# Squared norms of queries and keys from a Gram matrix of the weights, summed on VectorE (layer-1 mixing)

## The chip, the cores and the metric

One core of one Trainium2 chip runs the whole program in one launch. The metric is the device time of that launch in microseconds; less is better. TensorE is PE in the rows, VectorE is DVE, ScalarE is ACT, GpSimd is POOL and the queue that issues plain DMAs is SP.

## The reference, cut to what matters

The program is a graph network of two layers on 3125 nodes with 256 features. The change lies in the mixing block of layer 1, whose inputs are the layer-normalised rows `xn` (3125 x 256):

```
scale = KD ** (-0.25)                        # 8 heads, KD = 256
q = (einsum('bsd,dhk->bshk', xn, Wq) + bq) * scale
k = (einsum('bsd,dhk->bshk', xn, Wk) + bk) * scale
v =  einsum('bsd,dhk->bshk', xn, Wv) + bv
def _phi(x, proj):                           # proj is 256 x 256
    u  = einsum('bshd,md->bshm', x, proj)
    sq = 0.5 * sum(square(x), axis=-1, keepdims=True)
    return exp(u - sq) / sqrt(M) + 1e-6
phi_q, phi_k = _phi(q, proj), _phi(k, proj)
kv   = einsum('bshm,bshk->bhmk', phi_k, v)
z    = einsum('bshm,bhm->bsh', phi_q, phi_k.sum(axis=1))
attn = einsum('bshm,bhmk->bshk', phi_q, kv) / z[..., None]
out  = einsum('bshk,hkd->bsd', attn, Wo) + bo
```

Beside it stands the graph attention over 53,248 padded edges, whose query, key and value rows are gathered by index. Both blocks read the same `xn`.

## The kernel before, in words

**The stage.** `stage_layer1_mix` does the mixing on TensorE and ScalarE and, beside it, the edges of the graph attention on GpSimd (gathers) and VectorE (arithmetic, class `Edges1`). Its engines run four instruction streams written out by hand; nothing is moved by a scheduler, and semaphores tie the streams together.

**Slots.** The stream is cut into 400 slots: 8 heads of 50 slots (`HEAD`), the first 25 for the key tiles and the next 25 for the query tiles (`T` = 25 tiles of `P` = 125 nodes). In slot g:
- TensorE first makes `ZU` (`kernels`, L2104). Two matmuls of 512 columns, one for each half of the 256 input features, give for 125 nodes the projected row itself (columns 0 to 255, called Z) and its product with `proj` (columns 256 to 511, called U). `ZU` has three banks, so slot g waits until the features of slot g-3 are made. The trace shows each float32 matmul as two passes, so four `ZU` passes a slot.
- ScalarE (`features`, L2206 to L2216) squares Z with a running sum, negates the sum into `nb`, and makes `PHI` as the exponential of U plus `nb`.
- TensorE then adds a key tile to `AP` (`key_sums`, L2115, `SUMS` = 2 slots late), or turns a query tile (`turn`, L2125, 3 slots late) and multiplies it out (`outputs`, L2147, 6 slots late).
- VectorE adds each output to `ACC` (`add`, L2281 to L2287, 7 slots late). `UP` has two banks, so `outputs` of a slot waits for the `add` of the slot before.

**Weights.** `M` holds per head and kind (queries, keys) a 256 x 512 matrix: the weights in columns 0 to 255 and weights times `proj` in the rest. It is prepared in place: TensorE turns the raw weights (L2066, slots 5, 11 and 17), VectorE writes `WT` (L2270 to L2274, `turned_weights`), TensorE multiplies by `PJ` (L2077) and turns `WT` back (L2081, slots 8 and 14), and ScalarE copies both to `M` (L2196, L2197, `keep_products`). Biases ride in the last feature (`UNIT`), which is held at one.

**The edges.** The 416 columns of edges are taken 8 at a time (`STEPS1` = 52 steps n). For each step GpSimd issues 8 gathers of query rows (L1842, two buffers) and 8 of key-and-value rows (L1849, three buffers, one of them in `X`). It waits before the queries of step n until VectorE has reduced step n-2 (`q_used`, L1883), and before the keys and values until the carried row of step n-2 is added (`carried`, L1907) and step n-3 is stored (SP, L1855). VectorE works each step in six pieces (`piece`): 0 the product of queries and keys (L1880), 1 its reduction to scores (L1883), 2 the two scans (L1891 to L1897), 3 the weighting of the value rows (L1902, behind an exponential that ScalarE makes, L1923), 4 and 5 the running sums (L1907 to L1917). A fixed rule places them, four pieces in five slots, from slot 8 on:

```
def piece_at(slot):
    return max(0, min(STEPS1 * PIECES1, (slot - 8) * 4 // 5))
...
                for g in range(TILES + ADD):
                    if query(g - ADD) is not None:
                        add(query(g - ADD))
...
                    for e in range(piece_at(g), piece_at(g + 1)):
                        edges.piece(v, e)
```

VectorE waits in piece 0 for the gathers, and in piece 3 for ScalarE's exponential, which stands in ScalarE's stream behind `features` of the same slot.

## Time and profile before

| | us |
|---|---|
| median of 3 runs | 3395.55 (3389.21 to 3395.92) |
| the profiled execution | 3399.17 |
| its span in the trace | 3397.4 |
| this stage's slots, first `ZU` to last `add` | 1320.7 to 2541.9 of the span |
| busy in the span: PE, DVE, ACT, POOL | 2586.6, 1872.7, 1103.2, 1809.3 |

Busy time is what an engine spent in instructions of its own; the wait rows say how long an engine stood still and what released it. A row of the trace names the line of the kernel, the engine, the operation, and the tiles written and read. Times in a timeline count from the start of the span. "issue" as a releaser means that nothing in the profile was waited for.

### The profile page before, as it was taken

The page shows a single profiled execution, that of the slowest core. Times are in us where ns is not written, and L with a number is a line of the kernel's source. Part 1 is how long each engine was busy: PE and PEld are TensorE (multiplying, and loading weights), DVE is VectorE, ACT ScalarE, POOL GpSimd, SP SyncE. Part 2 cuts the span into 40 slices and gives each one's busy share as a digit, 9 for nine tenths or more (in the row PEclk, how much of TensorE's full clock was granted, in tenths as well). Part 3 has the DMA queues.
Part 4 walks back from the last instruction along what each step waited for, and adds up shares of the span by engine and source line. Part 5 has one row for each costly group of instructions (what it writes and reads, how often), then busy time and mean ns, then how long its engine had stood idle before and what let it go on. Part 6 is the DMA issues. An engine that isn't in the chain of part 4 may idle for free. (4 is left out here: it accounts for less than half of the span.)

```text
span 3397.4 us, 38590 instructions
## 1 busy us (share of the span) xinstructions
PE 2586.6 (76%) x10245; PEld 1549.9 (46%) x10245; DVE 1872.7 (55%) x3687; ACT 1103.2 (32%) x3046; POOL 1809.3 (53%) x1711
## 2 busy tenths in 40 slices
PE   1854546897379586999989999899983687674993
PEld 0321212333257344565655556565653576452662
DVE  4448876786675302667665757576664686310001
ACT  0310001442032232545444444444440366331220
POOL 0248886776420105677777777777743542104323
PEclk8975556887589798999999999999995799787997
DMA  2224544666200125566666666666643000104554
GB/s 87 76 87 150 166 158 139 202 200 198 67 19 0 47 96 146 186 191 202 183 199 202 184 198 187 193 185 197 186 131 101 17 1 1 64 7 154 183 181 131
DMA packets 213929, 450.35 MB, mean 133 GB/s; under 512 B 47586, under 2 KB 131643, under 8 KB 209162
## 3 DMA queue, kind: packets, MB, share of 16 engines
q0 software_dynamic: 94720, 276.02, 28.2%
q1 hardware_dynamic: 114878, 168.26, 14.5%
q10 hardware_dynamic: 4160, 4.10, 0.4%
q8 instruction: 70, 1.15, 0.1%
q14 instruction: 101, 0.83, 0.1%
HBM read 304.83 MB, written 143.32 MB: 132 GB/s over the span
## 5 line engine op out<-in xcount | busy, mean ns | idle before, releaser
L2104 PE MATMUL ZU<-M,XNT 128*125 128x512 f32 x1600 | 760.3, 599 | 1.2 <-ACT M L2197 1.2
L397 POOL DMA_INDIRECT G<-support,SRC x416 | 482.6, 1160 | 196.9 <-issue 112.1
L2104 PEld LDWEIGHTS ZU<-M,XNT 128*125 128x125 f32 x1600 | 298.5, 189 | 224.8 <-issue 202.6
L1849 POOL DMA_INDIRECT kv<-keys_and_values,SRC x272 | 309.8, 1139 | 82.9 <-issue 82.9
L2211 ACT ACTIVATE squares<-ZU 125x256 f32<-125x256 f32 x400 | 153.3, 383 | 539.8 <-PE ZU L2104 539.7
L1842 POOL DMA_INDIRECT X<-queries,DST x208 | 230.9, 1110 | 111.8 <-issue 62.7
L1842 POOL DMA_INDIRECT q<-queries,DST x208 | 239.2, 1150 | 68.8 <-issue 63.1
L420 DVE SCALAR_TENSOR_TENSOR G<-G,SAME 128x256 f32<-128x256 f32 x416 | 202.0, 486 | 104.1 <-DMA G<-support,SRC 73.4
L2147 PE MATMUL UP<-KO,PQT 128*125 128x257 f32 x800 | 215.0, 392 | 50.5 <-DVE ACC L2287 50.2
L665 PE MATMUL PS<-PHIBUF,QKV 125*32 125x512 f32 x400 | 91.6, 1006 | 186.9 <-DVEq L369 186.9
L2115 PE MATMUL AP<-PHI,XN 125*128 125x256 f32 x800 | 205.7, 379 | 0.0
L2216 ACT ACTIVATE PHI<-ZU,nb 125x256 f32<-125x256 f32 x400 | 189.3, 473 | 28.6 <-issue 1.6
L2115 PEld LDWEIGHTS AP<-PHI,XN 125*128 125x128 f32 x800 | 150.9, 189 | 103.9 <-issue 92.6
L1849 POOL DMA_INDIRECT X<-keys_and_values,SRC x144 | 161.5, 1122 | 51.2 <-issue 43.3
L2147 PEld LDWEIGHTS UP<-KO,PQT 128*125 128x125 f32 x800 | 139.5, 192 | 70.6 <-issue 55.7
L1610 DVE TENSOR_TENSOR Y<-YP,BE 125x256 f32<-125x256 f32 x32 | 13.6, 425 | 279.3 <-PE YP L1587 279.3
L804 ACT ACTIVATE PHIBUF<-PS 128x500 f32<-128x500 f32 (+1 forms) x224 | 103.3, 549 | 142.6 <-PE PS L716 141.7
L1006 PE MATMUL PT<-IDENT,XS 125*128 125x125 f32 x150 | 43.6, 397 | 107.2 <-DVE XS L977 98.9
L789 ACT ACTIVATE nsd<-nrm 125x32 f32<-125x32 f32 (+2 forms) x12 | 2.8, 236 | 376.3 <-DVE nrm L507 376.3
L368 DVE TENSOR_TENSOR PHIBUF<-KEYBUF 125x2176 f32<-125x2176 f32 x50 | 121.3, 2425 | 5.8
L1576 PE MATMUL HP<-XT,W 128*128 128x500 f32 x256 | 111.3, 593 | 6.0 <-issue 4.7
L1587 PE MATMUL YP<-WE,HT 128*125 128x256 f32 x512 | 112.6, 381 | 3.4 <-issue 2.6
(420 smaller groups left out, 5009.1 us busy)
## 6 DMA issues: line engine op xcount, KB each, us to landing
running_sums<-G SPq DMA_DIRECT2D x104, 512.0 KB, 3.2
running_sums<-kv SPq DMA_DIRECT2D x34, 1088.0 KB, 5.6
running_sums<-X SPq DMA_DIRECT2D x18, 1088.0 KB
G<-support,SRC POOLq DMA_INDIRECT x416
keys_and_values<-OUT SPq DMA_DIRECT2D x25, 253.9 KB
kv<-keys_and_values,SRC POOLq DMA_INDIRECT x272, 3.8
rows_by_expert<-zeros SPq DMA_DIRECT2D x8, 500.0 KB
XR<-rows_by_expert SPq DMA_DIRECT2D x8, 500.0 KB
```

Of the source, the lines that this page charges most:

```text
L368: v.tensor_tensor(PHI[:].rearrange("p h (o i) -> p h o i", i=DH), once, shifted, ALU.mult)
L397: self.nc.gpsimd.indirect_dma_start(out=self.G[:, t, :], out_offset=None, in_=self.table, in_offset=bass.IndirectOffsetOnAxis(ap=self.k.SR ...
L420: v.scalar_tensor_tensor(G[:, t, :], G[:, (t - 1) % CW, :], k.SAME[:, bass.ds(n * CW + t, 1)], G[:, t, :], ALU.mult, ALU.add)
L1576: ins = nc.tensor.matmul(HP[:, c % 3, 0:SP_COLS], r.W1[:, kc, c, :], XT[:, kc, :, :], start=(kc == 0), stop=(kc == KC - 1))
L1587: ins = nc.tensor.matmul(YP[:, b % 2, 0:D], HT[:, c, b * P:b * P + P], WE[:, b, c * D:(c + 1) * D], start=(c == 0), stop=(c == HC - 1))
L1842: gather(out=self.Q[n % 2][:, t, :], out_offset=None, in_=k.queries, in_offset=bass.IndirectOffsetOnAxis(ap=k.DST[:, edge:edge + 1], axis= ...
L1849: gather(out=self.KV[n % 3][:, t, :], out_offset=None, in_=k.keyval, in_offset=bass.IndirectOffsetOnAxis(ap=k.SRC[:, edge:edge + 1], axis= ...
L2104: ins = nc.tensor.matmul(ZU[0:P, g % 3, :], XNT[:, c, n * P:n * P + P], M[g // T % 3][:, c, :], start=(c == 0), stop=(c == KC - 1))
L2115: ins = nc.tensor.matmul(AP[:, c, :], XN[:, n, c * 128:c * 128 + 128], PHI[g % 4][:], start=False, stop=False, skip_group_check=True)
L2147: ins = nc.tensor.matmul(UP[0:P, q % 2, 0:D + 1], PQT[q % 4][:, r, :], KO[:, r, :], start=(r == 0), stop=(r == 1))
L2211: nc.scalar.activation(squares[:], ZU[0:P, g % 3, 0:KD], ACT.Square, scale=QSCALE * 0.5 ** 0.5, accum_out=sq[:, b:b + 1])
L2216: nc.scalar.activation(PHI[b][:], ZU[0:P, g % 3, KD:512], ACT.Exp, bias=nb[:, b:b + 1]).then_inc(phi_ready, 1)
```

## The change

Before, a squared norm was the sum of the squares of Z. The change writes it as a quadratic form of the input row, x G x', with G the Gram matrix of the weights over their 256 output features.

- **TensorE, preparation** (L2081; L2080 after): the four transposes that turned `WT` back are replaced by four matmuls of `WT` with itself: the upper left block and the one right of it (256 columns, two matmuls) and the lower right block (128 columns, two matmuls).
- **ScalarE, preparation**: the second copy to `M` becomes three of 128 x 128; the block right of the diagonal is doubled, and the one below it is neither made nor read.
- **TensorE, each slot** (`kernels`): the second of the two `ZU` matmuls has 384 columns in place of 512.
- **ScalarE, each slot** (`features`): the square with its running sum and the negation go, with the two drains between them; what is left is the exponential, which now waits for VectorE.
- **VectorE, each slot** (`norms`, new): one `tensor_tensor_reduce` multiplies the first 256 columns of `ZU` by the row tile of `XN`, scales, and sums into `nb`. It stands first in the slot, ahead of `add` and of the pieces, and waits for `ZU` of this slot.
- **Distances**: key sums stand three slots late in place of two, and `A_KEEP` and `KO_MADE` one slot later.

```diff
@@ -1978,8 +1978,7 @@
         AT = s.sb("AT", [128, KC, KD])
         PHI = [s.sb(f"PHI{b}", [P, KD]) for b in range(4)]
         PQT = [s.sb(f"PQT{b}", [128, 2, P]) for b in range(4)]
-        squares = s.sb("squares", [P, KD])
-        sq = s.sb("sq", [P, 4])
+        squares = s.sb("squares", [P, 4, KD])
         nb = s.sb("nb", [P, 4])
         rz = s.sb("rz", [P, 2])
         last_row = s.sb("last_row", [128, KC])
@@ -1993,14 +1992,14 @@
         raw_loaded = {m: sem("loaded_" + m) for m in "qkvo"}
         w_turned, wt_ready, prod_ready, m_ready, vo_ready = (
             sem(x) for x in ("w_turned", "wt_ready", "prod_ready", "m_ready", "vo_ready"))
-        zu_ready, phi_ready, phi_used = sem("zu_ready"), sem("phi_ready"), sem("phi_used")
+        zu_ready, nb_ready, phi_ready, phi_used = sem("zu_ready"), sem("nb_ready"), sem("phi_ready"), sem("phi_used")
         a_zeroed, at_ready, ko_ready, ko_kept = (sem(x) for x in ("a_zeroed", "at_ready", "ko_ready", "ko_kept"))
         pqt_ready, o_ready, up_free = sem("pqt_ready"), sem("o_ready"), sem("up_free")
         edges = Edges1(k, s)
 
-        SUMS, TURN, OUT, ADD = 2, 3, 6, 7
+        SUMS, TURN, OUT, ADD = 3, 3, 6, 7
         Q_TURN, Q_PROD, K_TURN, K_PROD, V_TURN, V_PROD = 5, 8, 11, 14, 17, 20
-        A_KEEP, KO_MADE, KO_KEPT = T + 1, T + 3, T + 4
+        A_KEEP, KO_MADE, KO_KEPT = T + 2, T + 4, T + 4
 
 
         def preps(m, h):
@@ -2078,8 +2077,8 @@
                                              start=(kc == 0), stop=(kc == KC - 1))
                     for c in range(KC):
                         for kc in range(KC):
-                            ins = nc.tensor.transpose(UP[:, 1, c * KD + kc * 128:c * KD + kc * 128 + 128],
-                                                      WT[:, kc, c * 128:c * 128 + 128], k.IDENT[:])
+                            ins = nc.tensor.matmul(UP[:, 1, c * KD:(c + 1) * KD - c * 128], WT[:, kc, c * 128:c * 128 + 128],
+                                                   WT[:, kc, c * 128:D], start=(kc == 0), stop=(kc == KC - 1))
                     ins.then_inc(prod_ready, 1)
 
                 def values_out(h):
@@ -2101,8 +2100,9 @@
                         pe.wait_ge(phi_ready, g - 2)
                     n = g % T
                     for c in range(KC):
-                        ins = nc.tensor.matmul(ZU[0:P, g % 3, :], XNT[:, c, n * P:n * P + P], M[g // T % 3][:, c, :],
-                                               start=(c == 0), stop=(c == KC - 1))
+                        ins = nc.tensor.matmul(ZU[0:P, g % 3, c * 128:512], XNT[:, c, n * P:n * P + P],
+                                               M[g // T % 3][:, c, c * 128:512], start=(c == 0), stop=(c == KC - 1),
+                                               skip_group_check=True)
                     ins.then_inc(zu_ready, 1)
 
                 def key_sums(g):
@@ -2194,8 +2194,10 @@
                 def keep_products(m, h, j):
                     act.wait_ge(prod_ready, preps(m, h))
                     nc.scalar.activation(M[j % 3][:, :, KD:512], UP[:, 0, :].rearrange("p (c m) -> p c m", c=KC), ACT.Copy)
-                    nc.scalar.activation(M[j % 3][:, :, 0:KD], UP[:, 1, :].rearrange("p (c m) -> p c m", c=KC), ACT.Copy
-                                         ).then_inc(m_ready, 1)
+                    nc.scalar.activation(M[j % 3][:, 0, 128:KD], UP[:, 1, 128:KD], ACT.Copy, scale=2.0)
+                    for c in range(KC):
+                        ins = nc.scalar.activation(M[j % 3][:, c, c * 128:c * 128 + 128], UP[:, 1, c * KD:c * KD + 128], ACT.Copy)
+                    ins.then_inc(m_ready, 1)
 
                 def keep_values(h):
                     act.wait_ge(prod_ready, preps("v", h))
@@ -2204,15 +2206,10 @@
 
                 def features(g):
 
-                    act.wait_ge(zu_ready, g + 1)
+                    act.wait_ge(nb_ready, g + 1)
                     if g >= 4:
                         act.wait_ge(phi_used, g - 3)
                     b = g % 4
-                    nc.scalar.activation(squares[:], ZU[0:P, g % 3, 0:KD], ACT.Square, scale=QSCALE * 0.5 ** 0.5,
-                                         accum_out=sq[:, b:b + 1])
-                    act.drain()
-                    nc.scalar.activation(nb[:, b:b + 1], sq[:, b:b + 1], ACT.Copy, scale=-1.0)
-                    act.drain()
                     nc.scalar.activation(PHI[b][:], ZU[0:P, g % 3, KD:512], ACT.Exp, bias=nb[:, b:b + 1]).then_inc(phi_ready, 1)
 
                 def keep_turned(g, q):
@@ -2274,6 +2271,14 @@
                     v.tensor_copy(WT[:, :, UNIT], bias[:, "qkv".index(m), h, :])
                     v.drain().then_inc(wt_ready, 1)
 
+                def norms(g):
+
+                    v.wait_ge(zu_ready, g + 1)
+                    if g >= 4:
+                        v.wait_ge(phi_ready, g - 3)
+                    v.tensor_tensor_reduce(squares[:, g % 4, :], ZU[0:P, g % 3, 0:KD], XN[:, g % T, :], -0.5 * QSCALE ** 2, 0.0,
+                                           ALU.mult, ALU.add, nb[:, g % 4:g % 4 + 1]).then_inc(nb_ready, 1)
+
                 def add(q):
                     h, n = q // T, q % T
                     z = rz[:, q % 2:q % 2 + 1]
@@ -2304,6 +2309,8 @@
                 turned_weights("k", 0)
                 for g in range(TILES + ADD):
                     h, i = g // HEAD, g % HEAD
+                    if g < TILES:
+                        norms(g)
                     if query(g - ADD) is not None:
                         add(query(g - ADD))
                     if g < TILES:
```

What this makes of the streams is seen in three places. The first is VectorE at slots 7 to 10 of the stage, where the pieces of the edges begin (`WT` is the turned weights, `X` the first gather buffer, `scores` the products' sums). Before:

```order
L2270 COPY last_row<-TP 128x2
L2272 TENSOR_TENSOR WT<-TP,last_row 128x512
L2274 COPY WT<-bias 128x2
L1880 TENSOR_TENSOR X<-X 128x2048
L1883 TENSOR_REDUCE scores<-X 128x8x8
L1885 TENSOR_SCALAR scores<-maxima,SAME 128x8
L1886 COPY mask<-SAME 128x8x8
```

With the change:

```order
L2279 ISA squares,nb<-ZU,XN 125x256
L2279 ISA nb 125x1
L1880 TENSOR_TENSOR X<-X 128x2048
L2279 ISA squares,nb<-ZU,XN 125x256
L2279 ISA nb 125x1
L1883 TENSOR_REDUCE scores<-X 128x8x8
L1885 TENSOR_SCALAR scores<-maxima,SAME 128x8
L1886 COPY mask<-SAME 128x8x8
L2279 ISA squares,nb<-ZU,XN 125x256
```

Nothing stood before between VectorE's weights of slot 6 and its first pieces; now each slot has a pair of instructions, the sum of products and the read of its accumulator, and the first of the pair waits for TensorE.

The second place is TensorE at the stage's first slots (`AP` takes the key sums). Before:

```order
L2081 MATMUL UP<-IDENT,WT 128x128 x4
L2104 MATMUL ZU<-M_264,XNT 125x512 x6
L2115 MATMUL AP<-PHI_270,XN 128x256 x2
L2104 MATMUL ZU<-M_264,XNT 125x512 x2
L2115 MATMUL AP<-PHI_271,XN 128x256 x2
```

With the change:

```order
L2080 MATMUL UP<-WT 128x256 x2
L2080 MATMUL UP<-WT 128x128 x2
L2103 MATMUL ZU<-M_264,XNT 125x512
L2103 MATMUL ZU<-M_264,XNT 125x384
L2103 MATMUL ZU<-M_264,XNT 125x512
L2103 MATMUL ZU<-M_264,XNT 125x384
L2103 MATMUL ZU<-M_264,XNT 125x512
L2103 MATMUL ZU<-M_264,XNT 125x384
L2103 MATMUL ZU<-M_264,XNT 125x512
L2103 MATMUL ZU<-M_264,XNT 125x384
L2115 MATMUL AP<-PHI_270,XN 128x256 x2
```

The first key sum stands behind four pairs of `ZU` matmuls, where it stood behind three, and every second one of a pair is narrower.

The third place is ScalarE around the copies of slot 8. Before:

```order
L2216 ACTIVATE PHI_270<-ZU,nb 125x256
L2196 ACTIVATE M_265<-UP 128x2x256
L2197 ACTIVATE M_265<-UP 128x2x256
L2211 ACTIVATE squares,sq<-ZU 125x256
L2214 ACTIVATE nb<-sq 125x1
L2216 ACTIVATE PHI_271<-ZU,nb 125x256
```

With the change:

```order
L2213 ACTIVATE PHI_270<-ZU,nb 125x256
L2196 ACTIVATE M_265<-UP 128x2x256
L2197 ACTIVATE M_265<-UP 128x128
L2199 ACTIVATE M_265<-UP 128x128 x2
L2213 ACTIVATE PHI_271<-ZU,nb 125x256
L2213 ACTIVATE PHI_272<-ZU,nb 125x256
```

One activation a slot is left of three, and a preparation has four copies in place of two.

## Rows read from the trace of the kernel before

**Rows 1.** Busy time by engine, stage's slots; columns: length, engines, clock, DMA share, GB/s

```profile
1320.00:2542.00 1222.00, 1170.06 (x4000) 704.96 (x4000) 807.67 (x1515) 572.20 (x1917) 924.28 (x814) 0.98 0.63 187
```

**Rows 2.** Groups by line, GpSimd, 1290 to 2510 us: busy, mean ns | idle before, releasers

```profile
L1849 POOL DMA_INDIRECT kv<-keys_and_values,SRC x272 | 309.8, 1139 | 82.9 <-issue 82.9
L1842 POOL DMA_INDIRECT q<-queries,DST x208 | 239.2, 1150 | 68.8 <-issue 63.1 <-DVE scores L1883 5.8
L1842 POOL DMA_INDIRECT X<-queries,DST x208 | 230.9, 1110 | 111.8 <-issue 62.7 <-POOLq L107 45.0 <-DVE scores L1883 4.1
L1849 POOL DMA_INDIRECT X<-keys_and_values,SRC x144 | 161.5, 1122 | 51.2 <-issue 43.3 <-DVE carried_rows L1907 8.0
```

**Rows 3.** Timeline, GpSimd, its last long wait and its last gather: start, us

```profile
1385.46 1.12 POOL L1849 DMA_INDIRECT X<-keys_and_values,SRC  x1 [7.67 <-DVE carried_rows L1907]
...
2507.85 0.95 POOL L1849 DMA_INDIRECT X<-keys_and_values,SRC  x1 [0.31 <-issue]
```

**Rows 4.** Waits of VectorE, 1320 to 2542 us: total, times, longest

```profile
DVE carry L1900 <- ACT exps L1923: 149.6, 49, 8.2
DVE q L1880 <- DMA kv<-keys_and_values,SRC: 64.2, 12, 11.7
DVE last_row L2270 <- PE TP L2066: 45.1, 8, 20.0
DVE X L1880 <- DMA kv<-keys_and_values,SRC: 23.1, 6, 8.1
DVE X L1880 <- DMA X<-keys_and_values,SRC: 17.6, 4, 8.0
DVE rz L2281 <- PE UP L2147: 16.7, 27, 1.5
DVE q L1880 <- DMA X<-keys_and_values,SRC: 16.5, 3, 7.9
```

**Rows 5.** Groups by line, TensorE, 1320 to 2542 us

```profile
L2104 PE MATMUL ZU<-M,XNT 128*125 128x512 f32 x1600 | 760.3, 599 | 1.2 <-ACT M L2197 1.2
L2147 PE MATMUL UP<-KO,PQT 128*125 128x257 f32 x800 | 215.0, 392 | 50.5 <-DVE ACC L2287 50.2 <-DVE ACC L2284 0.3
```

**Rows 6.** Timeline, TensorE, end of slot 8's preparation, slots 9 and 10

```profile
1344.49 0.60 PE L2081 MATMUL UP<-IDENT,WT 128*128 128x128 f32 x4
1344.93 1.88 PE L2104 MATMUL ZU<-M,XNT 128*125 128x512 f32 x4
1346.64 1.03 PE L2115 MATMUL AP<-PHI,XN 125*128 125x256 f32 x4
1347.51 1.88 PE L2104 MATMUL ZU<-M,XNT 128*125 128x512 f32 x4
```

**Rows 7.** Timeline, VectorE, the same operation in layer 0, and the instruction behind it

```profile
921.87 0.42 DVE L981 CUSTOM_DVE_ANT_0 prod<-XS,wr 125x256 f32<-125x256 f32 x1
922.22 0.08 DVE L981 DVE_READ_ACCUMULATOR2_ANT w<- 125x1 f32 x1
922.37 0.65 DVE L977 TENSOR_SCALAR XS<-X,MV,RSTD 125x256 f32 x1
```

**Rows 8.** Timelines, GpSimd and VectorE: a gather beside piece 0, one beside `add`

```profile
2443.83 2.31 POOL L1842 DMA_INDIRECT q<-queries,DST  x1 [0.30 <-issue]
2443.03 2.29 DVE L1880 TENSOR_TENSOR X<-X 128x2048 f32<-128x2048 f32 x1 [1.69 <-DMA X<-keys_and_values,SRC]
...
2479.18 0.94 POOL L1849 DMA_INDIRECT kv<-keys_and_values,SRC  x1 [0.30 <-issue]
2479.29 0.48 DVE L2287 SCALAR_TENSOR_TENSOR ACC<-UP,rz,ACC 125x256 f32<-125x256 f32 x1
```

**Rows 9.** Timeline, VectorE, start of the last step's piece 0 and the last `add`

```profile
2511.88 2.28 DVE L1880 TENSOR_TENSOR q<-q,X 128x2048 f32<-128x2048 f32 x1
...
2541.51 0.48 DVE L2287 SCALAR_TENSOR_TENSOR ACC<-UP,rz,ACC 125x256 f32<-125x256 f32 x1
```

**Rows 10.** Busy time by engine in a later stage; columns as in rows 1

```profile
2700.00:2850.00 150.00, 131.84 (x829) 115.34 (x828) 126.36 (x370) 95.39 (x210) 54.71 (x72) 1.00 0.00 1
```

## The prediction

> **What bounds the kernel now.** I first read the busy time of the stage's slots [rows 1]: in 1222 us TensorE is busy 1170 us, and it looks like the bound. The waits say otherwise. TensorE stands 50 us for VectorE's `add` [rows 5], and VectorE stands 121 us (64.2 + 23.1 + 17.6 + 16.5) for gathered rows to land [rows 4]. So I read GpSimd. Its 832 gathers take 941 us, with 252 us of issue between them, 45 us ahead of the stage, and only 18 us (5.8 + 4.1 + 8.0) in which it waits for VectorE [rows 2]. Its last long wait ends at 1385.5 us; from there to 2508.8 us it issues gather behind gather [rows 3]. What the reader is to see: **GpSimd runs through with no gap for 1123 us**, TensorE is 96% busy because it is nearly as long, and all three are tied together by the fixed places of the pieces. At the end VectorE starts the last step at 2511.9, three us behind the last gather, and the last `add` ends 30 us later, at 2541.9 [rows 3, 9].
>
> GpSimd's pace is its own. A gather costs 0.95 us and 0.30 us of issue, 1.25 us in all, but beside VectorE's piece 0 it takes 2.31 us [rows 8]. 832 x 0.95 us are 790 us, so 151 us of the 941 come from VectorE's long instructions with two inputs in SBUF. A step of 16 gathers takes 16 x (941 + 252) / 832 = 22.9 us, and as four pieces stand in five slots a step is 7.5 slots: the gathers allow 3.06 us a slot.
>
> **TensorE, removed and added.** `ZU` of a slot takes 1.71 us for four passes, 0.43 us a pass of 512 columns [rows 6]. Two passes lose 128 of their columns: 0.21 us a slot, 400 slots, **85 us less**. The four transposes of a preparation take 0.44 us, 0.11 us each at 128 columns. The Gram matmuls are four passes of 256 columns at 0.21 us and four of 128. No row has such a narrow plain float32 pass; it lies between 0.11 (its columns) and 0.21 us (a pass no shorter than at 256), so a preparation costs 1.3 to 1.7 us, and 16 of them add 14 to 20 us. Net, TensorE has 65 to 71 us less to do. I give this no worth, because the gathers cover it: a key slot goes from 2.58 us [rows 6] to 2.37 us, further below their 3.06 us. Before the first slot the change adds about 1.5 us on the path (Gram 1 us, two more copies on ScalarE about 0.5 us), which the same cover takes.
>
> **ScalarE** loses two activations, an accumulator read and two drains a slot. It is busy 572 of 1222 us [rows 1] and bounds nothing. Its copies of a preparation become four in place of two; 32 small copies more are hidden in the same idle time. What it does give: the exponential of the edges stands behind `features`, and VectorE waits 149.6 us in 49 times for it [rows 4], 3 us each. This wait shortens, since VectorE now comes to it only after its own norm. Between nothing and all of it I keep a third, 1 us a time and 50 us in all, as the `PHI` activation still stands ahead of it.
>
> **VectorE, added.** The same operation in layer 0 takes 0.42 us, its accumulator read is a second instruction, and the next instruction starts 0.50 us behind it [rows 7]. There both inputs lie in SBUF; here one is in PSUM. The bounds are 0.42 us, the operation without its read [rows 7], and 0.60 us, `ACC`'s 0.48 us (same size, from PSUM) [rows 8] with a read and a gap behind it. I take 0.50: **400 x 0.50 = 200 us more**. Does it fit? VectorE stands 333 us of the 1222 in the waits of [rows 4], so it is occupied for 889. With 200 of norms, 50 of waits for the exponentials and 30 at the start, where it now waits for `ZU` of slot 9, it needs 1169 us. It fits, with **53 us to spare**, where before it had 121 us of waiting for gathers.
>
> **The new wait.** `norms` stands first in the slot; `add` and the pieces are queued behind it, and GpSimd waits for pieces 1 and 4. In front of slot 9 VectorE used to run ahead. Now its first piece starts when `ZU` of slot 9 is done, at about 1347 us [rows 6]; with two norms, 2.4 us of piece 0 and 2.3 us of its reduction GpSimd may go on at about 1353 us, some 11 us later than before: the wait of 4.1 us [rows 2] becomes 15. The gathers behind it then come later by as much, so the 5.8 us wait falls away, and the third ends with `carried` in slot 21, where TensorE is 22 x 0.21 = 4.7 us ahead and some 3 to 4 us behind for the Gram products and the start. It ends at 1384 to 1386 us, as before [rows 3]. The three waits only change places, and the last gather stays at 2508 to 2510 us.
>
> **The end.** From the last step's piece 0 to the last `add`, VectorE has seven more norms among the pieces (3.5 us), two behind them (0.5 to 1 us) and one shorter wait for an exponential (-2 us): 2 to 2.5 us later. The step before it gives 1 to 2 us more, where VectorE and not the landing decides. Sum: -1 to +1 for the gathers, +3 for the end, so **+3 us**. The profiled execution at 3399.17 would become 3402; it lies 3.6 us above the median of the runs, so in the median 3395.55 + 3 = 3399 us (rounded up). About 0.2%, 6.8 us, is what a measurement can tell from no change; the three runs before lie 6.7 us apart.
>
> **The rivals.**
>
> *VectorE's lockstep becomes the bound (slower).* VectorE may no longer run ahead of TensorE, and TensorE no more than three banks of `ZU` ahead of VectorE. Its price without any give: the 889 us hold about 128 of `add` (200 x 0.64: 0.48 for `ACC` [rows 8] and about 0.16 for the reciprocal) and an estimated 30 of weights (24 x 1.2), so 312 pieces take 2.34 us each. In five key slots, four take 2.34 + 0.5 us and the empty one TensorE's 2.37: 2.75 us a slot, and 0.45 of preparation on TensorE. In five query slots, four take 2.34 + 0.5 + 0.64 us and one TensorE's 2.58 (1.50 `ZU`, 0.22 for two transposes, 0.86 for an output, as wide as the key sums of [rows 6]): 3.3 us. 200 x (3.2 + 3.3) = 1300 us, 78 us over 1222. The banks give back a part; at half of it the kernel takes 3395.55 + 39 = 3435 us. It decides once the ties cost over the 53 us to spare. For it: TensorE's waits for `ACC` show how a late VectorE stops it [rows 5]. Against: three banks are some 7 us of give, more than a piece is long. Chance 0.27, and from 3403 us up.
>
> *The norm holds the gathers back (slower).* Piece 0 does [rows 8]. 104 such instructions of 2.3 us cost GpSimd 151 us, 0.63 us a us; 400 x 0.42 us at that rate are 106 us: 3502 us. Against: the gather beside `ACC`, one input in PSUM as here, takes 0.94 us [rows 8]. Chance 0.07. The Trainium skill ("SBUF — State Buffer", section "Who interferes with whom") says that a VectorE instruction with at most one SBUF input doesn't contend with GpSimd, and by it this price is nothing; the trace agrees for `ACC`. The same section infers that `tensor_tensor` leaves descriptor generation alone; here the trace disagrees, 2.31 against 0.94 us, so I don't take its word as settled.
>
> *TensorE's saving shows (faster).* Were the matmuls the bound, the time would be 3395.55 - 68 = 3328 us. Against is all of [rows 2, 3]. A smaller form: GpSimd's waits vanish, 18 us, 3378 us. Chance 0.10 together.
>
> *The narrow pass isn't shorter (the change doesn't do what it says).* A pass of 384 columns then costs 0.43 us as before, and TensorE has 14 to 20 us more. It stays under the gathers' pace at 1170 + 20 of 1222 us, but with no give: 3399 to 3410 us. Against: passes go by their columns [rows 6]. Chance 0.03.
>
> TensorE's clock is no rival of its own: a later stage keeps it at 1.00, 2.4 GHz, with TensorE 88% busy [rows 10], and here it would be at 1100 of 1222 us, 90%.
>
> **How the numbers follow.** The forecast, 3399 us, has 0.53, and its own range is 3390 to 3403. The 8-in-10 range goes from 3388 us, which leaves out the faster case, to 3440 us, which takes in most of the lockstep and leaves out the port. Faster by over 0.2%: 0.10. Within 0.2%: 0.54, the forecast and a share of the narrow pass. Slower by over 0.2%: 0.36, the lockstep 0.27, the port 0.07 and the rest.
>
> **What would show it.** Right: GpSimd's last gather still ends at 2508 to 2510 us, with a mean near 1.14 us a gather; its waits for VectorE stay at 15 to 20 us, all before 1390 us; `ZU` has passes of two lengths, 0.43 and 0.32 us apart; TensorE's waits grow from 50 to over 100 us, now in `ZU` or key sums for `PHI`; VectorE's wait for gathers falls from 121 to 40 to 60 us. Wrong, for the lockstep: GpSimd waits for `scores` or `carried_rows` all through the stage, and VectorE hardly waits for gathers. Wrong, for the port: gathers lengthen beside the norms. Wrong, for TensorE: the last gather ends tens of us early.

## The result, and the profile after

| | before | with the change |
|---|---|---|
| median, same chip | 3389.33 us (3385.69 to 3395.92) | 3410.82 us (3407.92 to 3413.43) |
| ratio, 95% interval | | 1.006 (1.0047 to 1.0073) |
| profiled execution (span) | 3399.17 (3397.4) | 3412.35 us (3410.6) |
| stage: first `ZU` to the end of the last `add` | 1320.7 to 2541.9: 1221.2 us | 1320.6 to 2558.3: 1237.7 us |
| last gather ends | 2508.8 us | 2523.7 us |
| from there to the last `add` | 33.1 us | 34.5 us |

The kernel became **slower, by 0.6%** (16 to 25 us). The stage itself is 16.5 us longer. In the two profiled executions the whole differs by only 13 us, because that of before lay 10 us above the median of its group. Outside the stage, where the kernels are alike, the fourteen traces of this document take between 2164 and 2178 us (2176 before, 2173 with the change), so the stage is compared by itself.

Busy time by engine in the stage, columns as in [rows 1]:

```profile
1320.00:2558.00 1238.00, 1124.24 (x4060) 722.72 (x4060) 948.38 (x2314) 299.83 (x748) 942.63 (x814) 0.97 0.62 184
```

TensorE's busy time is 46 us less than in [rows 1], in a stage that is 16 us longer, and ScalarE's 272 us less. VectorE has 141 us more in its busy time, which doesn't count the gaps that an instruction brings.

TensorE's groups by line: idle before, with what ended it.

```profile
L2103 PE MATMUL ZU<-M,XNT 128*125 128x512 f32 x800 | 418.9, 605 | 16.2 <-ACT PHI L2213 14.9 <-ACT M L2199 1.3
L2103 PE MATMUL ZU<-M,XNT 128*125 128x384 f32 x800 | 326.9, 491 | 0.0
L2147 PE MATMUL UP<-KO,PQT 128*125 128x257 f32 x800 | 217.5, 395 | 63.5 <-DVE ACC L2292 53.7 <-DVE ACC L2289 7.4 <-ACT PQT L2219 1.0
```

TensorE's timeline from the end of slot 8's Gram products, columns as in [rows 6]:

```profile
1341.56 1.47 PE L2080 MATMUL UP<-WT 128*128 128x256 f32 x8
1342.86 1.67 PE L2103 MATMUL ZU<-M,XNT 128*125 128x512 f32 x4
1344.37 1.03 PE L2115 MATMUL AP<-PHI,XN 125*128 125x256 f32 x4
1345.23 1.67 PE L2103 MATMUL ZU<-M,XNT 128*125 128x512 f32 x4
```

A key slot takes 2.37 us (1342.86 to 1345.23), against 2.58 in [rows 6]; `ZU` 1.51 us of it. The eight Gram passes take 1.30 us, 0.86 more than the four transposes, 14 us over 16 preparations. By these steps TensorE has some 66 us less to do (400 x 0.20 - 14), of which the busy time shows 46; what makes the difference is not settled. TensorE waits 112 us in the stage, counting rows not shown here, and 61 of them are for `ACC`.

VectorE's waits in the stage, columns as in [rows 4]:

```profile
DVE squares L2279 <- PE ZU L2103: 75.4, 69, 8.3
DVE squares L2279 <- issue: 49.1, 249, 0.6
DVE carry L1900 <- ACT exps L1923: 34.3, 47, 2.4
DVE q L1880 <- DMA kv<-keys_and_values,SRC: 30.1, 10, 7.7
DVE X L1880 <- DMA X<-keys_and_values,SRC: 17.4, 3, 7.1
DVE q L1880 <- DMA X<-keys_and_values,SRC: 15.5, 4, 7.7
DVE X L1880 <- DMA kv<-keys_and_values,SRC: 13.7, 5, 6.5
```

The last four rows are the gathers: 76.7 us, where [rows 4] had 121.4. VectorE still waits for gathered rows, so GpSimd still sets the pace. GpSimd's groups, columns as in [rows 2]:

```profile
L1849 POOL DMA_INDIRECT kv<-keys_and_values,SRC x272 | 317.2, 1166 | 82.9 <-issue 80.1 <-DVE carried_rows L1907 2.7
L1842 POOL DMA_INDIRECT X<-queries,DST x208 | 239.3, 1151 | 121.3 <-issue 62.5 <-POOLq L107 44.8 <-DVE scores L1883 13.7
L1842 POOL DMA_INDIRECT q<-queries,DST x208 | 237.2, 1140 | 63.4 <-issue 63.1 <-DVE carried_rows L1907 0.3
L1849 POOL DMA_INDIRECT X<-keys_and_values,SRC x144 | 166.6, 1157 | 43.9 <-issue 43.0 <-DVE carried_rows L1907 0.9
```

This is where the time is. The idle time in front of the gathers is 311.5 us, against 314.7 in [rows 2]; one wait of 13.7 us is left of three with 17.9 in all (the waits for `carried_rows` are of 0.3 us each, the issue time that stands ahead of every gather). The gathers themselves take 960.3 us against 941.4, **18.9 us more**, for the same 832. The first gather of the stage started 0.8 us earlier (1296.8 against 1297.6), and 18.9 - 3.2 - 0.8 = 14.9 us is just how much later the last one ends. The tail after it gives 1.4 us more.

**Which gathers became longer.** A gather that nothing holds takes 0.95 us. Nearly every longer one ends 0.81 to 0.83 us after some VectorE instruction ends, and can be put down to that instruction. In one step of the kernel before, piece 0 starts right behind a gather's start:

```profile
1407.18 0.95 POOL L1842 DMA_INDIRECT X<-queries,DST  x1 [0.30 <-issue]
1408.43 1.94 POOL L1849 DMA_INDIRECT kv<-keys_and_values,SRC  x1 [0.31 <-issue]
1407.26 2.29 DVE L1880 TENSOR_TENSOR q<-q,X 128x2048 f32<-128x2048 f32 x1 [0.19 <-issue]
```

With the change, in another step:

```profile
2430.37 0.95 POOL L1842 DMA_INDIRECT X<-queries,DST  x1 [0.30 <-issue]
2431.62 3.01 POOL L1842 DMA_INDIRECT X<-queries,DST  x1 [0.30 <-issue]
2431.18 0.42 DVE L2279 CUSTOM_DVE_ANT_0 squares<-ZU,XN 125x256 f32<-125x256 f32 x1 [0.23 <-issue]
2431.53 0.08 DVE L2279 DVE_READ_ACCUMULATOR2_ANT nb<- 125x1 f32 x1
2431.53 2.29 DVE L1880 TENSOR_TENSOR q<-q,kv 128x2048 f32<-128x2048 f32 x1
```

In both, the gather in flight goes on as if nothing were there and the next one is held until 0.82 us after piece 0's end (1407.26 + 2.29 + 0.82 = 1410.37; 2431.53 + 2.29 + 0.82 = 2434.64). So with p the time from the start of the gather in flight to that of piece 0, the held gather starts 1.25 - p after piece 0's start, and takes 2.29 + 0.82 - (1.25 - p) = 1.86 + p, an excess of **0.91 + p over 0.95**. Piece 0 at p = 0.08 costs GpSimd 0.99 us, the same at p = 1.16 costs 2.06. This fits 45 of 50 such pairs before and 46 of 49 after to 0.1 us. Before, 23 of the 52 pieces 0 started within 0.25 us behind a gather's start, 14 of them at 0.07 to 0.09 us; with the change, where the norm stands ahead of them, 7 do, and the commonest phase is 0.38 to 0.39 us, with 11 pieces. The excess in us, worked out in this way from the traces:

| held by | before | change |
|---|---|---|
| piece 0 (L1880) | 65.0 | 75.1 |
| piece 3 (L1902) | 77.7 | 79.6 |
| piece 4, carried row and first sums (L1907 to L1913) | 0.8 | 7.7 |
| the rest | 9.8 | 10.2 |

Beside the norms themselves gathers take 0.94 to 0.95 us, as alone (55 gathers that have only norms and `add` beside them).

### The profile page after: what moved, and what is told of

Read it like the earlier page. It is cut to its first block and busy times, and to the rows that moved or that the text cites. A ratio compares the mean times of both kernels' runs of the same rounds, so it can differ in the third digit from the quotient of the medians.

```text
span 3410.6 us, 37947 instructions
## 1 busy us (share of the span) xinstructions
PE 2539.8 (74%) x10309; PEld 1569.0 (46%) x10309; DVE 2014.7 (59%) x4487; ACT 831.0 (24%) x1878; POOL 1835.7 (54%) x1711
## 3 DMA queue, kind: packets, MB, share of 16 engines
q8 instruction: 71, 1.16, 0.1%
## 5 line engine op out<-in xcount | busy, mean ns | idle before, releaser
L2103 PE MATMUL ZU<-M,XNT 128*125 128x512 f32 (+1 forms) x1600 | 679.6, 548 | 16.2 <-ACT PHI L2213 14.9
L1849 POOL DMA_INDIRECT kv<-keys_and_values,SRC x272 | 317.2, 1166 | 82.9 <-issue 80.1
L1842 POOL DMA_INDIRECT X<-queries,DST x208 | 239.3, 1151 | 121.3 <-issue 62.5
L1842 POOL DMA_INDIRECT q<-queries,DST x208 | 237.2, 1140 | 63.4 <-issue 63.1
L2279 DVE CUSTOM_DVE_ANT_0 squares<-ZU,XN 125x256 f32<-125x256 f32 x400 | 168.3, 423 | 124.8 <-PE ZU L2103 75.4
L368 DVE TENSOR_TENSOR PHIBUF<-KEYBUF 125x2176 f32<-125x2176 f32 x50 | 121.4, 2427 | 5.8
L1213 POOL TENSOR_TENSOR Y<-Y,b 125x1280 f32 x5 | 14.5, 2890 | 174.7 <-ACTq L1204 174.7
```

The lines of the kernel that those rows point to most:

```text
L368: v.tensor_tensor(PHI[:].rearrange("p h (o i) -> p h o i", i=DH), once, shifted, ALU.mult)
L1842: gather(out=self.Q[n % 2][:, t, :], out_offset=None, in_=k.queries, in_offset=bass.IndirectOffsetOnAxis(ap=k.DST[:, edge:edge + 1], axis= ...
L1849: gather(out=self.KV[n % 3][:, t, :], out_offset=None, in_=k.keyval, in_offset=bass.IndirectOffsetOnAxis(ap=k.SRC[:, edge:edge + 1], axis= ...
L2103: ins = nc.tensor.matmul(ZU[0:P, g % 3, c * 128:512], XNT[:, c, n * P:n * P + P], M[g // T % 3][:, c, c * 128:512], start=(c == 0), stop=( ...
L2279: v.tensor_tensor_reduce(squares[:, g % 4, :], ZU[0:P, g % 3, 0:KD], XN[:, g % T, :], -0.5 * QSCALE ** 2, 0.0, ALU.mult, ALU.add, nb[:, g ...
```

## The experiments

Three theories stand at the start. A: the norms' time on VectorE moves the pieces against the gathers, and GpSimd pays. B: the norm's tie to `ZU` of its own slot does it. C: the late start and the end of the stage do it. Each run has its median from five rounds, beside runs of the kernel before on the same chip: that has a median of 3395.28 us for e1 to e4, 3393.29 for e5 to e8 and 3389.33 for e9 to e12. Each has one trace. "Stage" is counted as in the table above.

**TensorE's saving taken back (e1).** The change, with the second `ZU` matmul at 512 columns again; the block below the diagonal, which it now reads, is set to zero once.

```diff
-  nc.tensor.matmul(ZU[0:P, g % 3, c * 128:512], ..., M[g // T % 3][:, c, c * 128:512], ...
+  nc.tensor.matmul(ZU[0:P, g % 3, :], ..., M[g // T % 3][:, c, :], ...
```

> The change with the second ZU matmul at 512 columns again, over a block of zeros below the diagonal: TensorE gets its 0.21 us a slot, 85 us in all, back. Gathers as the bound: the same time as the change within 0.3% (3411 us, up to 10 us either way), last gather near 2523 us. TensorE or the two-way tie as the bound: some 30 to 85 us slower, 3440 to 3495 us.

3410.41 us, ratio 1.0042 (1.0029 to 1.0054), stage 1231.5 us, gathers 951.0 us. With 85 us put back on TensorE nothing is lost: the stage is even 6 us shorter than with the change, and its gathers take 9 us less (the last one ends at 2515.7 us, where 2523 was expected). The saving is worth nothing here.

**The same VectorE work without a tie (e2).** The kernel before, with 400 `tensor_scalar` of 125 x 256 with a running sum, at each slot's start, and a drain every fourth slot.

```diff
+                    if g % 4 == 0:
+                        v.drain()
+                    if g < TILES:
+                        v.tensor_scalar(extra[:, g % 4, :], XN[:, g % T, :], 1.0, 0.0, ALU.mult, ALU.add,
+                                        accum_out=extra_sum[:, g % 4:g % 4 + 1])
```

> The kernel before, and 400 VectorE sums of the size of a norm (one SBUF input, nobody waits for them or is waited for), one at the start of each slot: VectorE's added time without the tie to TensorE. If the added time alone moves the pieces against the gathers and lengthens them: slower than before by 5 to 20 us (3395 to 3410 us), gathers lengthened by 10 to 20 us. If it is the tie that costs: within 5 us of before (3389 us).

3404.15 us, ratio 1.0031 (1.002 to 1.0042), stage 1230.0 us. The instruction takes 0.418 us and its read 0.083, as the norm does. It waits for nothing and nothing waits for it, and the kernel is 9 us slower, somewhat under half of the change's loss, from VectorE's time alone. But the gathers were expected to take 10 to 20 us more, and they take 5: 946.4 us. The last one ends 1215.2 us after the first one starts, where it was 1211.2, and the tail behind it is 37.9 us in place of 33.1. So about half of this loss lies in the tail, where VectorE finishes its own work, and not in the gathers.

**The change without its norms (e3).** `nb` is set once and ScalarE waits for `zu_ready`: this leaves out the squared norms.

```diff
-                    act.wait_ge(nb_ready, g + 1)
+                    act.wait_ge(zu_ready, g + 1)
-                    if g < TILES:
-                        norms(g)
```

> The change with the norms left out (nb is a constant, ScalarE waits for ZU itself): TensorE's saving alone, and VectorE free. Leaves out the squared norms. Gathers as the bound: as before within 10 us, 3380 to 3392 us, although TensorE has 70 us less to do. TensorE as a bound of its own: 3320 to 3350 us.

3396.06 us, ratio 1.0009 (0.9998 to 1.002), stage 1224.0 us. VectorE's waits in it:

```profile
DVE q L1880 <- DMA kv<-keys_and_values,SRC: 86.9, 13, 12.5
DVE carry L1900 <- ACT exps L1923: 61.5, 48, 6.9
DVE X L1880 <- DMA kv<-keys_and_values,SRC: 59.5, 13, 8.4
DVE X L1880 <- DMA X<-keys_and_values,SRC: 47.3, 6, 10.0
DVE q L1880 <- DMA X<-keys_and_values,SRC: 43.9, 7, 10.4
```

TensorE and ScalarE keep all that the change saves them, VectorE does nothing more, and the time is that of before. VectorE passes the gain on into 237.6 us of waiting for gathers. The gathers cover everything; the loss of time comes in with the norms. What does not fit a cause in the norms alone is that here too the gathers take 12.4 us more, 953.8 us; the waits for VectorE that shrink from 17.9 to 10 us and a shorter tail (31.5 us) hide it.

**Pieces four slots earlier**, in the kernel before (e4) and in the change (e7): the edges' pieces begin in slot 4.

```diff
-    return max(0, min(STEPS1 * PIECES1, (slot - 8) * 4 // 5))
+    return max(0, min(STEPS1 * PIECES1, (slot - 4) * 4 // 5))
```

> The kernel before with the pieces of the edges placed from slot 4 in place of slot 8: GpSimd's waits at the start (17.9 us) should shrink. Gathers as the bound: 8 to 15 us faster than before, 3375 to 3382 us. TensorE as the bound: no change, 3389 us.

> The change with the pieces placed from slot 4 in place of 8. Its GpSimd wait of 13.7 us at the start should nearly vanish, and TensorE has room at the end, where the kernel before had none (e4 gained nothing). Gathers as the bound: 8 to 15 us faster than the change, 3396 to 3403 us. VectorE or the tie as the bound: no change, 3411 us.

Before: 3394.75 us, ratio 1.0001 (0.9989 to 1.0013), stage 1220.6 us. The change: 3407.29 us, ratio 1.0041 (1.0026 to 1.0056), stage 1234.4 us. Both expected gains failed. The wait at the start did go, and in the first the last gather ends at 2491.3 us, 17 us earlier by the clock of the span and 12 us earlier counted from the stage's start (1314.9 us in this trace, 1320.7 before); but the last `add` comes 44 us behind it, where it was 33. The pieces are counted off in slots: with a step each 7.5 slots, pieces that begin four slots earlier end four slots earlier, and four more slots without a gather to wait for stand at the end. The start's loss had only been moved. So C is not the main cause (the change's loss is still 14 us with no wait at the start, and its interval overlaps that of the change), but head and tail cost what a fast stage could do without.

**A quarter of the gathers left out**, in the kernel before (e5) and in the change (e6): 6 of 8 per kind and step; the rows of the other two are zero, so a quarter of the edges is left out of the sums.

```diff
-            for t in range(CW1):
+            for t in range(CW1 - 2):
```

> The kernel before with 6 gathers in place of 8 for each kind and step (the last two columns are zeroed once and not gathered; leaves out a quarter of the edges' rows). GpSimd then needs some 270 us less than the 1211 us of its stretch. If gathers were the bound with TensorE close behind: 10 to 50 us faster than before, 3345 to 3385 us, TensorE the bound.

> The change with the same 6 gathers in place of 8. If the change is slower only through the gathers (it makes them longer, and they bound it): here, without them, it should be as fast as e5 or faster, since TensorE has 70 us less: 0 to 40 us under e5. If the tie between VectorE and TensorE, or VectorE's own load, is the cost: slower than e5 by 10 us or more, and not much faster than the change itself.

Before: 3322.47 us, ratio 0.9787 (0.9771 to 0.9803). The change: 3328.98 us, ratio 0.9812 (0.9796 to 0.9827). The stage, before and with the change, columns as in [rows 1]:

```profile
1318.00:2475.00 1157.00, 1151.03 (x4000) 696.84 (x4000) 807.00 (x1515) 572.97 (x1916) 669.39 (x612) 1.00 0.52 162
```

```profile
1315.00:2475.00 1160.00, 1101.74 (x4060) 711.26 (x4060) 946.57 (x2315) 300.55 (x748) 726.77 (x610) 1.00 0.53 162
```

With fewer gathers the kernel before becomes 71 us faster, more than the 10 to 50 expected, so they did bound it; now TensorE is 99% busy and bounds it at 1156 us. The change has 49 us less of TensorE's busy time and still takes 1160. As a whole it is 6.5 us slower than the kernel before with the same gathers, which is neither the "0 to 40 us under" of the one expectation nor the "10 us or more" over of the other. The waits of TensorE and VectorE in it say why:

```profile
PE UP L2150 <- DVE ACC L2295: 46.7, 60, 2.2
PE UP L2150 <- DVE ACC L2292: 7.3, 8, 2.2
```

```profile
DVE squares L2282 <- PE ZU L2106: 76.6, 74, 9.3
DVE squares L2282 <- issue: 47.8, 246, 0.6
DVE carry L1903 <- ACT exps L1926: 35.6, 47, 2.8
```

VectorE waits for no gather any more (GpSimd waits 223 us for VectorE), yet 77 us for `ZU`, and TensorE 54 us for `ACC`: each waits for the other, slot by slot. That is B, and it is real, with a bound of its own of about 1160 us with these gathers. It lies under the gathers' 1221, so as a bound it isn't what made the change slower; but it means that lifting the gathers alone would not bring TensorE's saving out.

**The norm behind the pieces (e8).** The change, with the norm after the slot's pieces in the 52 slots that hold a piece 0.

```diff
+                    late = any(e % PIECES1 == 0 for e in range(piece_at(g), piece_at(g + 1)))
-                    if g < TILES:
+                    if g < TILES and not late:
                         norms(g)
...
+                    if g < TILES and late:
+                        norms(g)
```

> The change with the norm behind piece 0 in the 52 slots that have one, so that piece 0 again follows piece 5's sums directly, as before. If the norm costs by moving piece 0 to a worse point of the gather in flight: gathers beside piece 0 lengthen by 1.0 to 1.1 us again in place of 1.4 where no landing releases it, and the last gather comes 5 to 12 us earlier; 3400 to 3406 us. If the lengthening is chance: no change, 3411 us; if the late norm stops TensorE: slower.

3401.34 us, ratio 1.0026 (1.0016 to 1.0036), stage 1227.9 us, gathers 951.8 us. As expected: moving 52 of 400 norms by one place, with no work less, gives back more than half of the loss. The medians are 8 us over before here and 21 us over before with the change (two chips, each with its own runs of before; the intervals don't meet). The stage is 10 us shorter, and its gathers take 9 us less. Piece 0 starts within 0.25 us behind a gather's start 24 times again, and its excess is 64.9 us, both as before.

**A short instruction ahead of piece 0 (e9).** The kernel before, with a fill of 128 x 256 and a drain ahead of each piece 0, 52 in all.

```diff
+            v.memset(self.spare[:], 0.0)
+            v.drain()
             v.tensor_tensor(Q, Q, KV[:, :, 0:D], ALU.mult)
```

> The kernel before with one small VectorE memset (some 0.3 us from start to start, 52 of them, 16 us in all) between the gathers' wait and piece 0, and nothing else. If the point of the gather in flight at which piece 0 starts sets the lengthening: where no landing releases it, it starts 0.3 to 0.4 us into a gather and no longer 0.1 us, a gather beside it is 0.2 to 0.3 us longer, gathers take 5 to 10 us more in all, and the kernel is 5 to 10 us slower than before. If it doesn't: within 3 us of before, since VectorE has 121 us of waits for gathers to spare.

3406.68 us, ratio 1.0049 (1.0035 to 1.0063), stage 1239.3 us, gathers 959.3 us. The first of them:

```profile
1330.91 0.27 DVE L1881 MEMSET spare<- 128x256 f32 x1 [0.27 <-issue]
1331.26 2.29 DVE L1883 TENSOR_TENSOR X<-X 128x2048 f32<-128x2048 f32 x1
```

Piece 0 comes 0.35 us later, which is 18 us over 52 steps, on an engine that had 121 us of waiting for gathers. The kernel loses 17 us, more than the 5 to 10 expected and nearly the whole loss of the change, and the gathers take 18 us more. 5 of the pieces 0 start within 0.25 us behind a gather's start. The fill itself holds none: the excess of gathers that are put down to neither piece is 11 us, as before. Here piece 3 has the larger part of the excess: 88.0 us against 77.7, piece 0 has 71.6 against 65.0. GpSimd doesn't wait longer for the later pieces: its waits for VectorE are 16.3 us (7.2 + 4.7 + 4.4), where they were 17.9. So the loss lies in the gathers that are held, though the phase formula was worked out for piece 0 alone.

**A slower beat of pieces.** Seven pieces in nine slots from slot 4, in place of four in five from slot 8: the kernel before (e10), the change (e11), and the change with the norm behind (e12).

```diff
-    return max(0, min(STEPS1 * PIECES1, (slot - 8) * 4 // 5))
+    return max(0, min(STEPS1 * PIECES1, (slot - 4) * 7 // 9))
```

> The kernel before with its pieces spread over all slots: from slot 4, seven in nine slots (four in five before), so that no slots are left ahead of and behind the stretch that the gathers set. Last gather near 2495 us, and the last add some 22 us behind it in place of 33. Gathers with head and tail as the bound: 15 to 30 us faster than before, 3363 to 3378 us. If TensorE's own waits decide: 0 to 5 us faster.

> The change with the same spread. Gathers with head and tail as the bound: 20 to 35 us faster than the change, 3370 to 3385 us, 5 to 15 us over e10 for the longer gathers. If VectorE's tie to TensorE bounds it instead: 3400 us or more.

> The change with the spread and the norm behind piece 0 where a slot has one: e8 and e11 together. If both gains are real and apart: 8 to 10 us under e11 and within 5 us of e10, 3365 to 3378 us. If they are one and the same slack: as e11.

| | median | ratio to before | stage | gathers | piece 0 within 0.25 us | its excess |
|---|---|---|---|---|---|---|
| before, spread | 3373.64 | 0.9954 (0.994 to 0.9967) | 1201.3 | 946.7 | 24 | 66.7 |
| change, spread | 3387.37 | 0.9994 (0.9984 to 1.0004) | 1212.1 | 959.2 | 8 | 73.1 |
| change, spread, norm behind | 3377.30 | 0.9957 (0.9944 to 0.997) | 1201.9 | 948.3 | 31 | 63.4 |

The last gather and the last `add` of the first:

```profile
2493.42 0.95 POOL L1849 DMA_INDIRECT X<-keys_and_values,SRC  x1 [0.30 <-issue]
```

```profile
2518.11 0.48 DVE L2287 SCALAR_TENSOR_TENSOR ACC<-UP,rz,ACC 125x256 f32<-125x256 f32 x1
```

The tail is 24.2 us in place of 33.1 and no wait is left at the start. The kernel before gains 16 us, **the fastest version that leaves nothing out**. Over it, the change still costs 14 us (3387.37 us, 2 us above the range expected), and with the norm behind the pieces 4 us, with intervals that overlap. So the last version has the norms on VectorE and is 12 us faster than before; the gain is the beat's, and the norms add nothing to it.

**What the runs leave.** Held gathers and phase in the runs with eight gathers and the beat of before, in the same reckoning, with the gathers' whole time and the tail, from the last gather's end to the last `add` (us):

| | piece 0 within 0.25 us | excess piece 0, 3, 4 | gathers | tail |
|---|---|---|---|---|
| kernel before | 23 | 65.0, 77.7, 0.8 | 941.4 | 33.1 |
| 400 idle sums in it (e2) | 17 | 65.7, 80.6, 6.0 | 946.4 | 37.9 |
| fill ahead of piece 0 (e9) | 5 | 71.6, 88.0, 1.0 | 959.3 | 34.4 |
| change | 7 | 75.1, 79.6, 7.7 | 960.3 | 34.5 |
| wide `ZU` (e1) | 13 | 69.3, 77.7, 8.2 | 951.0 | 35.7 |
| no norms (e3) | 14 | 72.5, 82.2, 0.7 | 953.8 | 31.5 |
| norm behind (e8) | 24 | 64.9, 80.9, 8.0 | 951.8 | 33.9 |

Each is one execution, and a few us of it are chance. Two things are steady: with a norm or its like in each slot piece 4 holds gathers for 5 to 7 us more, and a norm or a fill directly ahead of piece 0 raises its share by 4 to 10 us. Two runs limit theory A. The idle sums take VectorE's time at the same place as the norms, yet piece 0's share stays at 65.7 us and the gathers take only 5 us more. And with no norm at all, only the lighter TensorE and ScalarE, the gathers take 12.4 us more, held by pieces 0 and 3; any change of timing moves these phases. So the norms' time alone is not the whole of it.

What is shown is where the loss lies, in gathers that VectorE's pieces hold longer, and that more than half of it hangs on 52 norms that stand ahead of piece 0. How the rest divides between the norms' time, their wait for `ZU` (theory B in a small form: on one chip the change with wide `ZU` has 3410.41 us and the idle sums 3404.15, with intervals that overlap) and the quicker slots of TensorE and ScalarE is open, and the parts need not add up. Why piece 3's share moves by up to 10 us was not settled, and no version was tried that ties a piece's start to a gather's end.

## Why the prediction was wrong about the gathers, and right in the rest

The forecast was 3399 us, +3; it came out at +21 (16 to 25). That is above the 3390 to 3403 us that the forecast's own case allowed. It is inside the range of 3388 to 3440 us only by luck, since the range reached so far up for the lockstep, which is not what happened.

- *What bounds the kernel*: right. GpSimd runs from 1350.3 to 2523.7 us with no wait over 0.3 us, and a quarter fewer gathers gave 71 us.
- *TensorE's saving and its worth*: right by the passes, which take 0.43 and 0.32 us: 2.37 us a key slot, 14 us for the Gram products at the lower end of 14 to 20. TensorE's busy time fell by 46 us, for the 65 to 71 of the sum. No worth: undone, it cost nothing.
- *VectorE's added time*: right in size. The norm takes 0.42 us and 0.08 for its read, and the next instruction starts 0.35 us behind its start. 400 x 0.35 = 140 us and 49.1 us of issue ahead of it are 189 us, for the 200 predicted. The wait for exponentials is 34 us (50 kept), that for gathers 76.7 (40 to 60 predicted).
- *The start*: right in the main. The 4.1 us wait became 13.7 (15 predicted; GpSimd went on at 1350.3, not 1353) and the 5.8 us one went. The 8.0 us one went too, in place of staying, which is part of why waits did not grow.
- *The end*: +1.4 us, for 2 to 2.5 and 1 to 2. The forecast was too high here.
- **The step that failed**: "The three waits only change places, and the last gather stays at 2508 to 2510 us", with the sum's "-1 to +1 for the gathers". The waits shrank to the one of 13.7 us, from 17.9 in all, and yet the last gather came at 2523.7 us, 14.9 us later. The sum took the gathers' own 941 us as fixed; they became 960.3, **18.9 us more**. I had read that 151 us of it come from VectorE's long instructions, called it "GpSimd's pace is its own", and multiplied by an average of 0.63 us a us only for the rival. The excess of piece 0 is not its length times a rate. It is 0.91 us plus the phase of its start, and the kernel before had piece 0 at a favourable phase in nearly half its steps. With a norm ahead of it that is lost, which is 10.1 of the 18.9 us; piece 4 has 6.9 and piece 3 has 1.9.
- *The port rival* asked whether gathers lengthen beside the norms. They don't, and its 106 us did not come. The cost goes by way of the pieces behind them. Its mechanism, VectorE holding gathers back, was nearer to what happened than the forecast.
- *The lockstep rival*: its sign, GpSimd waiting all through the stage, is absent. Its bound exists, but at about 1160 us (seen with six gathers) and not at the 1300 of the case with no give. Three banks of `ZU` may be what carries the difference; no run had fewer.
- *TensorE's saving shows*: no, and with fewer gathers it doesn't either.
- *The signs listed*: TensorE's waits over 100 us came (112), with 61 for `ACC` rather than for `PHI`; the mean gather is 960.3 / 832 = 1.154 us for the 1.14 that was to stay near (1.131 before). That difference of 0.02 us in a mean is the result. A sign written as "near 1.14" could not have seen it.

The Trainium skill ("SBUF — State Buffer", section "Who interferes with whom") infers that `tensor_tensor` leaves the descriptor generation of GpSimd alone. The trace disagrees in all of the runs: the gather that `tensor_tensor` holds takes 1.9 to 3.1 us in place of 0.95. The same section says that a VectorE instruction with at most one SBUF input doesn't contend with GpSimd, and by it the norm itself costs a gather nothing. The trace agrees: 0.94 to 0.95 us beside the norms.

## What to carry to other kernels

Where an engine that issues transfers sets the pace, look at the mean length of its instructions and not only at its waits, and ask what makes some of them long: a hundredth of a us in a mean over 832 gathers is 8 us. Work that is put into the idle time of another engine is free only if nothing behind it touches the pacing engine; a 0.4 us instruction ahead of one that holds gathers moves the moment at which it does. And of a fixed timetable ask what stands before its first beat and after its last: a slower beat with the same work gave 16 us here, where the work saved on TensorE and ScalarE gave nothing.

## What the runs showed of the hardware

- A VectorE `tensor_tensor` of 2.3 us with both inputs in SBUF holds the *next* gather that GpSimd starts, never the one in flight, until 0.82 us after its own end. GpSimd loses 0.9 us to 2.2 us by it, by the moment of its start within the 1.25 us of a gather and its issue. I had expected a cost in proportion to the time beside each other.
- Length isn't what holds a gather. The reduction behind piece 0 (L1883) is as long, 2.28 us, but has one input: in the kernel before, the 50 gathers that start during it, clear of piece 0's reach, take 0.94 to 0.95 us each.
- The sum of products (125 x 256, float32, one input in PSUM) lets the next VectorE instruction start 0.35 us after its own start (1344.57 to 1344.92 below), beside the 0.08 us read of its accumulator, where in [rows 7] the next came after 0.50 us. What it costs besides is 0.2 us of issue ahead of it.

```profile
1344.57 0.42 DVE L2279 CUSTOM_DVE_ANT_0 squares<-ZU,XN 125x256 f32<-125x256 f32 x1 [4.97 <-PE ZU L2103]
1344.92 0.08 DVE L2279 DVE_READ_ACCUMULATOR2_ANT nb<- 125x1 f32 x1
1344.92 2.29 DVE L1880 TENSOR_TENSOR X<-X 128x2048 f32<-128x2048 f32 x1
1347.39 0.42 DVE L2279 CUSTOM_DVE_ANT_0 squares<-ZU,XN 125x256 f32<-125x256 f32 x1 [0.18 <-issue]
```
